# Layer 3's expert tile loop: three groups of down products placed together, behind the next tile's first group of up products

### Which function is being tuned?

```python
topk_probs, topk_idx = jax.lax.top_k(probs, 2)
...
h1 = jnp.einsum('nc,ehc->neh', flat, w1)      # c = 64, h = 682, e = 8
h3 = jnp.einsum('nc,ehc->neh', flat, w3)
h = jax.nn.silu(h1) * h3
y = jnp.einsum('neh,ech->nec', h, w2)
out = jnp.einsum('ne,nec->nc', gates, y)
```

### Which lines change?

The three down groups of tile i - 1 now run one after the other behind `up(i, 0)`; `up(i, 1)` and `up(i, 2)` are followed by none. The last tile's three come behind the loop. The programs of the other engines are as they were.

```diff
                     up(i, g)
-                    if i or g:
-                        down(3 * i + g - 1)
+                    if g == 0 and i:
+                        for k in (3, 2, 1):
+                            down(3 * i - k)
                     if g == 1 and i:
                         turn_sum(i - 1)
-            down(3 * TILES - 1)
+            for k in (3, 2, 1):
+                down(3 * TILES - k)
             turn_sum(TILES - 1)
```

### What did one profiled run look like?

The page is one execution under the profiler, slowest core; times in us unless marked ns, Lnnn a source line. Parts: engine busy times, 40 slices in busy tenths (PEclk is TensorE's granted clock), DMA queues, the critical chain, the costliest instruction groups (busy, mean ns, idle before and its releaser), DMA issues.

```text
span 2238.2 us, 22402 instructions
## 1 busy us (share of the span) xinstructions
PE 1694.9 (76%) x7999; PEld 899.1 (40%) x7999; DVE 1489.4 (67%) x1747; ACT 889.6 (40%) x1163; POOL 1179.4 (53%) x657
## 2 busy tenths in 40 slices
PE   3887788888888788877996692499958860099996
PEld 1222232233222222235775462322435650077774
DVE  5988989898899988974656738722267774033333
ACT  3545655564646454424432110355423230044342
POOL 2988988898888888872350116200000005745653
PEclk7988988898989898888988555699969875599998
DMA  6655555665565555586130001100000000266665
GB/s 154 202 185 199 208 185 193 205 206 175 196 202 194 182 195 186 196 265 174 35 103 1 0 1 35 54 0 0 1 0 1 1 1 26 84 223 237 234 234 158
DMA packets 126881, 287.20 MB, mean 128 GB/s; under 512 B 41818, under 2 KB 74395, under 8 KB 121611
## 3 DMA queue, kind: packets, MB, share of 16 engines
q1 hardware_dynamic: 113818, 222.07, 30.7%
q0 software_dynamic: 12032, 63.37, 8.1%
q10 hardware_dynamic: 928, 0.44, 0.1%
HBM read 251.38 MB, written 36.01 MB: 128 GB/s over the span
## 4 chain that ended last, share of the span: by engine, by line
PE 48%; DVE 24%; POOL 10%; issue 10%; ACT 5%; SPq 2%; DMA 1%; DVEq 0%; POOLq 0%; ACTq 0%
PE ps L1545 13%; PE ps L2012 7%; POOL gbuf L1140 4%; DVE xs L627 4%; PE ps L1938 4%; DVE gbuf L627 4%; PE ps L1805 3%; PE ps L2025 3%; PE ps L1774 3%; PE ps L1956 3%; DVE ps L610 3%; POOL slot_rows L1212 3%; POOL ebuf L1133 2%; PE ps L1791 2%; SPq L416 1%
## 5 line engine op out<-in xcount | busy, mean ns | idle before, releaser
L1545 PE MATMUL ps<-gbuf,ident 128*128 128x512 f32 x1024 | 533.0, 658 | 0.0
L1140 POOL TENSOR_TENSOR gbuf<-xs,c_sb 128x1024 f32<-128x1024 f32 x128 | 300.6, 2355 | 68.0 <-DVE xs L627 67.6
L1140 POOL TENSOR_TENSOR gbuf<-gbuf,c_sb 128x1024 f32<-128x1024 f32 x128 | 300.2, 2355 | 56.7 <-DVE gbuf L627 52.2
L1545 PEld LDWEIGHTS ps<-gbuf,ident 128*128 128x128 f32 x1024 | 200.0, 206 | 270.4 <-issue 259.5
L1545 PE MATMUL ps<-bc,sel 48*128 48x512 bf16 x352 | 119.0, 422 | 178.2 <-DVE xs L627 97.6
L1090 DVE TENSOR_TENSOR sel<-zs,ps 128x512 f32<-128x512 f32 x117 | 80.5, 688 | 246.2 <-PE ps L2012 246.2
L1161 POOL COPY gbuf<-gbuf 64x1024 bf16<-64x1024 bf16 x8 | 16.3, 2035 | 423.7 <-DVE gbuf L717 423.7
L610 DVE TENSOR_TENSOR ps<-ps,du 128x1024 f32<-128x1024 f32 x176 | 213.5, 1213 | 30.0 <-PE ps L1545 29.4
L627 DVE TENSOR_TENSOR_SCAN gbuf<-ebuf,ps 128x1024 f32<-128x1024 f32 x96 | 219.4, 2286 | 12.1 <-ACT ps L1303 0.5
L1303 ACT ACTIVATE ps<-delta,A_neg 128x1024 f32<-128x1024 f32 x80 | 89.3, 1117 | 293.9 <-DVE gbuf L627 196.2
L1303 ACT ACTIVATE ebuf<-delta,A_neg 128x1024 f32<-128x1024 f32 x176 | 192.8, 1136 | 14.9 <-DVE gbuf L627 8.2
(11 more groups left out here) (373 smaller groups left out, 3172.5 us busy)
## 6 DMA issues: line engine op xcount, KB each, us to landing
c_sb<-bc_rows SPq DMA_DIRECT2D x256, 512.0 KB, 3.8
du<-bc_rows SPq DMA_DIRECT2D x80, 512.0 KB, 5.6
slot_rows<-blank SPq DMA_DIRECT2D x16, 784.0 KB, 11.0
expert_rows<-w_first SPq DMA_DIRECT2D x32, 192.0 KB, 5.0
Xpad<-in_W SPq DMA_DIRECT2D x8, 704.0 KB, 4.9
b_part_rows<-b_parts SPq DMA_DIRECT2D x16, 192.0 KB, 3.8
expert_rows<-zs SPq DMA_DIRECT2D x16, 192.0 KB, 4.8
xin<-in_x SPq DMA_DIRECT2D x8, 256.0 KB, 6.1
```

The source lines that it names most:

```text
L1140: nc.gpsimd.tensor_tensor(hc[:, u % RING, :], hs[u % RING], c_sb[:, u % RING, :], ALU.mult).then_inc(S["hc_ready"], 1)
L1545: last = mm(ps[0:n, first + h, :], lhsT, rhs[:, h * HALF:(h + 1) * HALF], start=start, stop=stop, **kw)
```

### How long did it take before?

| | |
|---|---|
| time, median of 3 runs | 2239.09 us (2238.95 to 2239.41) |
| the profiled execution: time, span | 2240.0 us, 2238.2 us |
| tile loop, 1957.36 to 2215.00 | 257.64 us for 39 tiles, 6.61 us each |
| in it: PE busy, granted clock | 257.64 us, 0.99 (1.00 from 1970 to 2202) |
| in it: DVE, ACT, POOL busy | 93.53, 103.05, 141.71 us |
| in it: DMA share, rate | 0.64, 225 GB/s |
| chain of waits, share of the whole span | PE 48%; DVE 24%; POOL 10%; issue 10%; ACT 5% |
| lines of the loop in that chain | L2012 (up) 7%, L2025 (down) 3% |

### Did it help?

Run time went down by 0.65%.

| | before | after |
|---|---|---|
| time, median (range) | 2239.02 us (2236.35 to 2239.41) | 2226.28 us (2223.71 to 2227.30) |
| span of the profiled execution | 2238.2 us | 2225.5 us |
| TensorE's loop, start of its first up product to start of its last down product | 1957.4 to 2216.2: 258.8 us | 1958.6 to 2203.7: 245.1 us |
| period of a tile without a wait | 6.61 us | 6.06 us |

The medians lie 12.7 us apart. The ratio of the two kernels' runs, 0.9935 (95% interval 0.9922 to 0.9947), would be 14.5 us (12 to 17). In the profiled executions the loop is 13.7 us shorter; it began 1.2 us later, behind code that the change does not touch.

What follows compares the result with a forecast made beforehand. The prediction took TensorE to bound the tile loop: from 2239.02 us, 0.54 us saved a tile, 21 us over 39 tiles, less 1 us allowed back for slow weight transfers, gave 2219 us, range 2213 to 2232.

Steps and rivals of the forecast that it cites:

- What bounds the loop: In the tile loop, TensorE is busy throughout at the full granted clock, and the other engines wait for it.
- the rival in which a denser stream draws a lower clock: Strongest rival, in the tile loop: granted clock falls to 0.9, its 237 us become 263, and the time 2245.
- What the change saves: On TensorE, two pairs of full-width/half-width boundaries fewer a tile save 0.54 us a tile, 21 us over 39 tiles.
- The milder rival: On TensorE, down groups in a row keep their 0.17 us gap each, and about 2232 us is left.
- No new gap before the transpose of the sum: On TensorE, the transpose of the sum, now behind an up group, costs no new gap; the saving depends on it.
- What the weights cost: Weights had 2.0 us spare; the period takes 1.1, VectorE's later gate about 0.4; 1 us allowed back for slow transfers.

### Why was the prediction right in its range and 7 us short of the time?

- **What bounds the loop: right.** The prediction said that TensorE, busy throughout at the full clock, sets the time, and that what counts is how long each step holds it. The granted clock in the loop stayed at 0.99 (of 2.4 GHz), as before, so the rival in which a denser stream draws a lower clock did not come about. In the loop after, TensorE stood still only while it waited for weights.
- **What the change saves: right, and the cause is shown.** The prediction put the gaps down to the switch of the array between full-width (128*128) up products and half-width (128*64) down products, 0.10 us going in and 0.17 coming out, and counted two pairs fewer a tile: a period of 6.07 us instead of 6.61. Tiles that do not wait run at 6.06. The parts are a little different from the sum: 0.19 us saved in the up groups and 0.30 in the down groups, 0.25 for a pair, and 0.06 in the transpose of the sum, for which the prediction counted nothing. With only two of the three groups together the kernel took 0.9964 of the time before and a tile 6.36 us, one pair's worth. With the down groups laid out at full width (half of their slots left out, so the output is not the reference's), in the old order and with the earlier fetch of the weights, it took 0.9847 of the time before, and both gaps were gone, though data types and waits still alternated. The Trainium skill, "TensorEngine Tiling (Array Packing)", section "Tiling Modes", says that changing the tiling mode, "not just tile", drains the TensorE; the traces agree, with the 0.25 us for a pair of changes and no gap from one half-width group to the next. The milder rival, in which down groups in a row keep their gap each, did not come about either: three of them took 1.46 us, with one gap behind them.
- **No new gap before the transpose of the sum: right.** An up group ahead of that f32 full-width transpose holds TensorE for 1.31 us, as it does ahead of another up group.
- **What the weights cost: the step that failed.** The prediction computed 2.0 us to spare for the median transfer, took off 1.1 for the shorter period and 0.4 for the later gate, and allowed 1 us because slow transfers might stall a few tiles. The terms of 1.1 and 0.4 were about right (1.1 and 0.5). But what is left, 6.9 us from issue to need where there had been 8.5, must hold for every transfer, and their spread in the loop was already in the trace of before: 6.2, 6.5 and 8.5 us for the shortest, median and longest. Seven tiles waited, and lost 7.5 us in all. So this term of the sum was too small by 6.5 us, most of the distance of 7.3 from the predicted 2219 to the measured 2226.3.
- **The range held it partly by luck.** Its upper end, 2232, is what the prediction gave for the milder rival, the gaps that stay. No term in it was a stall of this size.

The main cause of the measured outcome, then: the change takes four of six switches of the array's width out of each tile, 0.55 us a tile and 21 us in all (38 periods), and gives 7.5 us of it back where TensorE, now faster, and with VectorE's gate (and so the fetch behind it) later in the tile, needs the weights before slow transfers have landed. The run that shows the second half kept the changed order and issued the weights' fetch 6 us earlier: the waits vanished, the loop shrank by 7.9 us (0.4 of them in its first two up groups, where the granted clock was 0.60 instead of 0.54), and the ratio went from 0.9935 to 0.9901 (2219.4 us). The same edit on the old order gave 1.0004 (0.9995 to 1.0014), so it recovers this loss and nothing else. With the weights fetched early in both, the new order took 22.1 us less than the old one. Why some transfers take 8 or 9 us instead of 6.5 was not tried.

### What carries over to other kernels?

Group matmuls by the width of the array that they use before grouping them by anything else: each pair of switches between full and half width cost about a quarter of a microsecond here, with the same arithmetic on both sides. When a loop gets faster, recompute the interval from the issue of each prefetch to its need, and compare it with the longest transfer of the trace, not the median; then move the issue up to just behind the last reader of its buffer, away from waits that it doesn't need.

### What did the runs show of the hardware?

- A pair of switches between bf16 matmuls at 128*128 and f32 matmuls at 128*64 held TensorE for 0.25 us, 0.10 going in and 0.15 coming out. Between bf16 and f32 matmuls that were both at 128*128 there was no gap (an up group of 1.31 us).
- Four half-width f32 matmuls of 128 columns took 0.43 us, two full-width ones 0.45 us: laying the products out at half width moved twice the columns in the same time, as long as nothing else stood between them.
- Weight transfers of one size, 128 rows of 10.5 KB gathered by index, took 6.2 to 8.5 us at a mean of 231 GB/s in the loop before, and up to 9.0 us at 236 GB/s in the loop after. At 257 GB/s, with the issue early enough, none of them was late.
